# A graph network's dense phase: another order of work in 14 of its steps, deviations on another engine for six blocks, one copy from another bank

### Which function is being tuned?

```python
x = layernorm(x + sigmoid(gcn(gcn(x, W1, b1), W2, b2)))    # two graph convolutions
x0 = x
for l in range(4):                                         # four gated steps
    m = x @ weight[l]
    agg = segment_sum(m[src], dst)                         # zero for most nodes
    r, z = sigmoid(i_r + h_r), sigmoid(i_z + h_z)          # i_* of agg, h_* of x
    n = tanh(i_n + r * h_n)
    x = (1 - z) * n + z * x
out = layernorm(x0 + x + x0)
```

### Which lines change?

Halves 7 to 20 get lists of their own on TensorE, ScalarE and VectorE (`grouped_half`): the same instructions in another order. GpSimd gathers a group's edge records (`first_record`) ahead of the rows of its own nodes (`first_own`). For blocks 1 to 6 the reciprocal deviation of the normalisation is no longer a power on GpSimd but a square root on ScalarE with a reciprocal and one correcting step on VectorE. In the short halves the third staged copy goes through `MG` instead of `MU`, and some waits and places move with it.

```diff
@@ -696,9 +704,9 @@
             if kind == 0:
                 first_rows(i, j)
             elif kind == 1:
+                first_record(i, j)
+            else:
                 first_own(i, j)
-            else:
-                first_record(i, j)
     def second_rows(i, j0, j1):
         if i == 0 and j0 == 0:
...
+        if d + 1 < D and d + 1 not in BY_TABLE:
             norms(d + 1)
         transfers(at + AHEAD, at + EACH)
...
+    def grouped_half(d):
+        i, h, h2 = hop1(d), hT[d % 2], hT[(d - 1) % 2]
+        pe.wait_ge(x1_ready, d + 1)
+        reset(d, 0, x1T)
+        pe.wait_ge(sig_ready, d + 2)
+        pe.wait_ge(e_ready[2], d - 1)
+        back(MU, xT, JD, sb_filled)
+        new(d, 0, x1T)
+        if i is not None:
+            first_by(i)
+        update(d, 0, x1T)
+        pe.wait_ge(h_ready, done(d - 2, 3))
+        pe.wait_ge(u_ready, d + 2)
+        back(MU, h, JD, t_filled[3])
+        pe.wait_ge(h_ready, done(d - 1, 1))
+        reset(d, 1, h2)
+        pe.wait_ge(v_ready, d - 1)
+        back(MU, h2, JD, t_filled[1])
+        new(d, 1, h2)
+        update(d, 1, h2)
+        pe.wait_ge(e_ready[1], d)
+        pe.wait_ge(ld_xr[d % 2], 16 * (d // 2 + 2))
+        turn(MU, xr[d % 2], JD, xt_filled)
+        pe.wait_ge(h_ready, done(d, 0))
+        reset(d, 2, h)
+        if i is not None:
+            first_own(i)
+        pe.wait_ge(xT_ready, d + 3)
+        back(MU, h, JD, t_filled[0])
+        update(d, 2, h)
+        new(d, 2, h)
+        if i is not None:
+            first_out(i)
+        pe.wait_ge(h_ready, done(d - 1, 2))
+        new(d, 3, h2)
+        pe.wait_ge(xn_ready, d + 2)
+        pe.wait_ge(e_ready[0], d + 1)
+        turn(MU, xn, JD, x1_filled)
+        reset(d, 3, h2)
+        pe.wait_ge(x1_ready, d + 2)
+        first_layer(zmm_filled)
+        update(d, 3, h2)
+        pe.wait_ge(sig_ready, d + 3)
+        back(MU, h2, JD, t_filled[2])
+        if hop1(d + 1) is not None:
+            first_turned(hop1(d + 1))
     for d in range(KEPT + 1):
+        if d in GROUPED:
+            grouped_half(d)
+            continue
...
             first_layer(zmm_filled)
         if odd:
             pe.wait_ge(h_ready, done(d - 1, 2))
-            if d + 2 < D:
-                pe.wait_ge(sig_ready, d + 3)
-            elif d + 1 < D:
-                pe.wait_ge(x1_ready, d + 2)
-            elif d < D:
-                pe.wait_ge(e_ready[0], d + 1)
+            if d < D:
+                for k, signal, first in ((1, g_ready, 1), (0, agg_ready, NC + 1), (3, hE_ready, 1)):
+                    if hop2(d, k) is not None:
+                        pe.wait_ge(signal, first + hop2(d, k))
             else:
                 pe.wait_ge(e_ready[1], d)
-            back(MU, h2, JD, t_filled[2])
+            back(MG if d < D else MU, h2, JD, t_filled[2])
     def rows_in(q):
...
+    def deviations_P(c):
+        act.wait_ge(eps_P, c + 1)
+        act.wait_ge(nmr_P, c)
+        n = columns_P(c)
+        nc.scalar.activation(sdP[:, 0:n], agP[:, 0:n, 1], ACT.Sqrt).then_inc(sd_P, 1)
...
-        nc.scalar.activation(flat(stg[n % 2][:, :, :]), MU[:, :], ACT.Identity).then_inc(e_ready[k - 1], 1)
+        of = MG if k == 3 and KEPT < d < D else MU
+        nc.scalar.activation(flat(stg[n % 2][:, :, :]), of[:, :], ACT.Identity).then_inc(e_ready[k - 1], 1)
...
+    def turned_messages(i):
+        act.wait_ge(m_filled, i + 1)
+        if i:
+            act.wait_ge(zD_filled, i)
+        w = blocks_c(i) * P
+        nc.scalar.activation(mT[:, 0:w], MG[:, 0:w], ACT.Identity).then_inc(mT_ready, 1)
+    def grouped_half(d):
+        i, k = hop1(d), hop1(d + 1)
+        if i is not None:
+            turned_messages(i)
+        norm2(d - 4, 0)
+        reset(d, 0)
+        norm2(d - 4, 1)
+        tanh(d, 0)
+        if k is not None:
+            messages(k, 0)
+        update(d, 0)
+        reset(d, 1)
+        staged(d, 2)
+        if k is not None:
+            own_rows(k, 0)
+        tanh(d, 1)
+        turned(d + 2)
+        update(d, 1)
+        reset(d, 2)
+        norm1(d + 1, 0)
+        if k is not None:
+            messages(k, 1)
+        staged(d, 1)
+        update(d, 2)
+        norm1(d + 1, 1)
+        tanh(d, 2)
+        x1(d + 1)
+        reset(d, 3)
+        sig(d + 2)
+        tanh(d, 3)
+        update(d, 3)
+        staged(d, 3)
+        if k is not None:
+            own_rows(k, 1)
     for d in range(KEPT + 1):
+        if d in GROUPED:
+            grouped_half(d)
...
+        if d + 1 in BY_TABLE:
+            deviations_P(d + 1)
...
+    def variances_P(c):
+        dve.wait_ge(ln1.aggr, c + 1)
+        if c >= 4:
+            dve.wait_ge(ln2.aggr, c - 3)
+        n = 2 * JD if c >= 4 else JD
+        V.tensor_scalar(agP[:, 0:n, 1], agP[:, 0:n, 1], EPS, None, ALU.add).then_inc(eps_P, 1)
+    def scales_P(c):
+        dve.wait_ge(sd_P, c)
+        dve.wait_ge(xn_ready, c)
+        if c >= 5:
+            dve.wait_ge(o_ready, c - 4)
+        n = 2 * JD if c >= 4 else JD
+        rs, of = rsP[:, 0:n], sdP[:, 0:n]
+        chain(V.reciprocal(rs, of))
+        chain(V.tensor_tensor(of, rs, rs, ALU.mult))
+        chain(V.tensor_tensor(of, of, agP[:, 0:n, 1], ALU.mult))
+        chain(V.tensor_scalar(of, of, -0.5, 1.5, ALU.mult, ALU.add))
+        V.tensor_tensor(rs, rs, of, ALU.mult).then_inc(rstd_P, 1)
+        dve.wait_ge(rstd_P, c + 1)
+        V.scalar_tensor_tensor(out=nmP[:, 0:n], in0=agP[:, 0:n, 0], scalar=-1.0, in1=rs,
+                               op0=ALU.mult, op1=ALU.mult).then_inc(nmr_P, 1)
     def u(e):
         dve.wait_ge(sb_filled, e + 1)
         if e:
...
+    def grouped_half(d):
+        k, b = hop1(d), hop1(d - 1)
+        if k is not None:
+            dve.wait_ge(mT_ready, k + 1)
+            segment(k, k, mT, k * JC * P)
+        gates_in(d, 0)
+        stats1(d + 1)
+        residual(d - 2)
+        moved(d, 0)
+        aggr(ln1, d + 1, JD, nmr_P, d + 1)
+        gated(d, 0)
+        gates_in(d, 1)
+        new_state(d, 0)
+        if k is not None:
+            zs_rows(k)
+        dve.wait_ge(v_ready, d - 1)
+        stats(ln2, d - 2, vO[(d - 2) % 3], 0, JD, JD)
+        if b is not None:
+            zD_scaled(b)
+        moved(d, 1)
+        if k is not None:
+            own(k)
+        gated(d, 1)
+        new_state(d, 1)
+        gates_in(d, 2)
+        if k is not None:
+            zD_rows(k)
+        moved(d, 2)
+        gated(d, 2)
+        gates_in(d, 3)
+        new_state(d, 2)
+        aggr(ln2, d - 2, JD, nmr_P, d + 2)
+        moved(d, 3)
+        gated(d, 3)
+        new_state(d, 3)
+        u(d + 2)
     for d in range(KEPT + 1):
         even, odd = d < D, 1 <= d <= D
+        if d in GROUPED:
+            grouped_half(d)
+            if d == max(FIRST) - 1:
+                tables()
+            continue
         if d == 0:
             u(1)
```

More of the change, by code:

```diff
@@ L110, in gcn_resnorm_ggnn_resnorm @@
     H2 = max(FIRST) + 2
+    GROUPED = range(min(FIRST), max(FIRST) + 1)
     assert H2 + 2 * (NC - 1) + 4 <= D + 1
@@ L259, in gcn_resnorm_ggnn_resnorm @@
         eps_P, rstd_P, nmr_P = sem("eps_ready_P"), sem("rstd_ready_P"), sem("nmr_ready_P")
+        BY_TABLE = range(1, 7)
+        sdP = sb("sdP", [P, 2 * JD])
+        sd_P = sem("sd_ready_P")
         eps_G, rstd_G, nmr_G = sem("eps_ready_G"), sem("rstd_ready_G"), sem("nmr_ready_G")
@@ L685, in first_record @@
                         pool.wait_ge(s_recsc[a], 16 * NT // 2)
+                if i >= 2 and j == 0:
+                    pool.wait_ge(ms_ready, i - 1)
                 gather(recS, rec[:, :], srcI, i * JC + j, 1, s_recg[i % 2], i * JC + j)
@@ L726, in _ @@
                     second_rows(m, 7, JC)
-                if d + 1 < D:
+                if d + 1 < D and d + 1 not in BY_TABLE:
                     norms(d + 1)
@@ L949, in _ @@
                     new(d, 0, x1T)
-                i = hop1(d)
-                if i is not None:
-                    first_by(i)
                 if d < D:
@@ L965, in _ @@
                     new(d, 1, h)
-                if i is not None:
-                    first_own(i)
                 if 1 <= d <= D:
@@ L1001, in _ @@
                     back(MU, h, JD, t_filled[0])
-                if i is not None:
-                    first_out(i)
                 if d < D:
@@ L1048, in _ @@
                     pe.wait_ge(sig_ready, d + 2)
-                    pe.wait_ge(e_ready[2], d - 1)
+                    if d == KEPT + 1:
+                        pe.wait_ge(e_ready[2], d - 1)
                     back(MU, xT, JD, sb_filled)
@@ L1062, in _ @@
                         pe.wait_ge(u_ready, d + 2)
+                    elif d < D:
+                        pe.wait_ge(x1_ready, D)
                     else:
-                        pe.wait_ge(e_ready[2], d - 1)
+                        pe.wait_ge(e_ready[0], D)
                     back(MU, h2, JD, t_filled[1])
@@ L1073, in _ @@
                     turn(MU, xr[d % 2], JD, xt_filled)
+                if d > KEPT + 1:
```

(21 more changed lines are left out.)

### Where does the old version spend its time?

One profiled execution on the slowest core, in us unless ns is written; L12 is line 12 of the kernel. 1 busy time (PEld: TensorE's weight loads), 2 busy tenths in 40 slices (PEclk: granted clock), 3 DMA queues, 4 the chain that ended last, 5 costly groups with the idle time before them and its releaser, 6 DMA issues. The chain is left out here.

```text
span 2414.3 us, 28704 instructions
## 1 busy us (share of the span) xinstructions
PE 2203.7 (91%) x8302; PEld 1192.5 (49%) x8302; DVE 2007.3 (83%) x4009; ACT 1672.2 (69%) x2556; POOL 1372.9 (57%) x1237
## 2 busy tenths in 40 slices
PE   5888999989999999999998898889999999988993
PEld 3444555545555555555554554444554545543441
DVE  4667789878899999999998888767778788789995
ACT  3567787877877888888887877765445445447664
POOL 3788788887871344444442343217707727737776
PEclk8989999999999999999999999999999999999997
DMA  4224445545453444444444433233323333354321
GB/s 128 93 79 134 151 145 179 163 147 164 143 178 125 157 141 151 155 155 153 150 153 147 163 126 130 106 130 95 93 85 94 93 90 103 89 158 121 99 82 54
DMA packets 220718, 307.94 MB, mean 128 GB/s; under 512 B 29476, under 2 KB 157210, under 8 KB 220306
## 3 DMA queue, kind: packets, MB, share of 16 engines
q1 hardware_dynamic: 187842, 255.66, 31.2%
q0 software_dynamic: 31360, 50.38, 8.6%
q10 hardware_dynamic: 1360, 0.07, 0.0%
HBM read 126.92 MB, written 180.36 MB: 127 GB/s over the span
## 5 line engine op out<-in xcount | busy, mean ns | idle before, releaser
L817 PE MATMUL pU<-hT,whT 128*128 128x512 f32 x1608 | 762.9, 608 | 70.9 <-ACT zS L1184 60.3
L817 PEld LDWEIGHTS pU<-hT,whT 128*128 128x128 f32 x1608 | 290.2, 193 | 378.5 <-issue 319.1
L1184 ACT ACTIVATE rS<-pU,brz 128x1024 f32<-128x1024 f32 (+2 forms) x309 | 289.4, 937 | 185.6 <-PE pU L1155 109.7
L1184 ACT ACTIVATE zS<-pU,brz 128x1024 f32<-128x1024 f32 (+2 forms) x309 | 286.6, 928 | 41.5 <-PE pU L817 27.4
L1566 DVE SCALAR_TENSOR_TENSOR rS<-pU,b,rS 128x1024 f32<-128x1024 f32 x183 | 233.5, 1276 | 60.5 <-ACT rS L1184 32.9
L630 POOL TENSOR_SCALAR rsP<-agP 128x16 f32<-128x16 f32 (+1 forms) x49 | 44.3, 905 | 413.4 <-DVE agP L1548 368.3
L817 PE MATMUL pU<-x1T,whT 128*128 128x512 f32 x588 | 272.5, 593 | 0.0
L1575 DVE TENSOR_TENSOR dS<-hT,rS 128x1024 f32<-128x1024 f32 x134 | 163.6, 1221 | 94.8 <-ACT rS L1197 94.0
L1582 DVE TENSOR_TENSOR dS<-dS,zS 128x1024 f32<-128x1024 f32 x183 | 223.2, 1219 | 22.4 <-ACT zS L1184 7.5
L1197 ACT ACTIVATE rS<-rS,b 128x1024 f32<-128x1024 f32 x183 | 209.4, 1144 | 40.6 <-DVE rS L1566 39.0
L1482 ACT ACTIVATE rS<-rS,b 128x512 f32<-128x512 f32 (+1 forms) x126 | 90.0, 714 | 201.8 <-DVE rS L1968 160.9
(11 more groups left out here) (238 smaller groups left out, 4466.7 us busy)
## 6 DMA issues: line engine op xcount, KB each, us to landing
tx<-stg SPq DMA_DIRECT2D x147, 512.0 KB, 2.8
xr<-in_x_dram SPq DMA_DIRECT2D x49, 512.0 KB, 3.8
tx<-xn SPq DMA_DIRECT2D x49, 512.0 KB, 3.0
xf<-tx SPq DMA_DIRECT2D x36, 512.0 KB, 4.3
out_dram<-vO SPq DMA_DIRECT2D x36, 512.0 KB, 5.2
tx<-stg SPq DMA_DIRECT2D x72, 256.0 KB, 2.2
xr<-tx SPq DMA_DIRECT2D x26, 256.0 KB, 3.1
xd_d<-hE SPq DMA_DIRECT2D x12, 512.0 KB, 5.8
```

The source lines that it names most:

```text
L817: ins = nc.tensor.matmul(to[:, b * 512:(b + 1) * 512], whT[:, c * P:(c + 1) * P], h[:, b * 512:(b + 1) * 512], start=True, stop=True)
L1184: return nc.scalar.activation(to, of, ACT.Sigmoid, bias=bias)
```

### How long did it take before?

| what | value |
|---|---|
| median of three runs | 2416.19 us |
| the profiled execution's own time, and its span | 2416.14 us, 2414.3 us |
| busy over the span: TensorE, VectorE, ScalarE, GpSimd | 2203.7 (91%), 2007.3 (83%), 1672.2 (69%), 1372.9 us (57%) |
| one gate of 1024 columns on TensorE (four passes) | 1.88 us |
| one VectorE operation of 128x1024 | 1.22 to 1.28 us |
| one reload of ScalarE's function table | 1.283 us |
| ScalarE's staging copies (`stg<-pM`, x147): idle before them over the whole span | 85.7 us, of which 85.0 us behind TensorE's transposes into pM |

### What did the forecast say?

The prediction took VectorE and TensorE to share the limit in halves 7 to 20, and a wait for GpSimd's normalisation to lie on the path in halves 1 to 6. Gains of 14, 7 and 5 us made 26 us: 2390 us, range 2370 to 2416.

### Did it help?

Change in run time: -2.4%.

The changed kernel takes 2358.59 us (median of four runs, 2355.73 to 2359.30) against 2415.83 us for the kernel before: a ratio of 0.976, with a 95% interval of 0.9743 to 0.9777. The forecast was 2390 us and its range ended at 2370 us, so the gain of 57 us is more than twice the 26 us forecast.

The account below looks back on a forecast made before the run.

Parts of the forecast that it names:

- the 14 halves with lists of their own: Halves 7 to 20: new order fills VectorE's waits, about 1.5 us in each of 13 halves with edge work; counted 14 us.
- the short halves: Twelve short halves: the third copy no longer waits for pM's turn, at 0.6 us per copy; counted 5 us.
- the term for the early halves: Halves 1 to 6: removing ScalarE's 23.9 us wait for GpSimd's normalisation, less the new way's costs; counted 7 us gained.
- a cut of 5 us: Halves 7 to 20: some 19 us from following the lists, counted as 14 us because every list has little slack.
- The price that the prediction took off: Halves 1 to 6: two 1.28 us table reloads, a square root, seven small VectorE operations, later result; 7 of 23.9 us kept.
- The mechanism that it named: Halves 7 to 20: segment scan and other edge operations stand where VectorE waited; with split normalisations, about 1.5 us per half.
- The limit: Halves 7 to 20: VectorE and TensorE share it, busy 33.4 and 35.1 of 37.0 us; only 3.6 us can go.
- The way to the other side: Grouped halves: tight lists make each operand 1 us late, reloads eat the early gain; 2426 us; slower had chance 0.15.

### Why was the prediction wrong?

The direction was right and each part of the change gained; each term of the sum was too small, and the range, which reached down to 2370 us only, was too high. The measured 2358.59 us is 57 us less than before. In the profiled executions the 14 halves with lists of their own gained 30.1 us (forecast 14), halves 1 to 6 gained 20.8 us (forecast 7) and the short halves 7.3 us (forecast 5); half 0 lost 1.2 us.

The main cause of the gain is the new order of work in the 14 halves: 22.1 us from the three lists and 8.0 us from the order of GpSimd's gathers. The steps that failed, by size, are the term for the early halves, where the wait alone was taken for the gain, which missed 13.8 us; the order of the gathers, which the sum put at nothing and which was worth 8.0 us; and a cut of 5 us from a count that was already too low.

- **The early halves: the wait alone was taken for the gain.** The prediction saw ScalarE wait 23.9 us for GpSimd's normalisation, with TensorE waiting behind it, and counted 7 us for taking it away. With the deviations moved and nothing else changed, these halves fell from 215.73 to 194.78 us. Two things were not seen.
  - Why the normalisation came late. GpSimd had 21 transfers and a normalisation to issue in each half and never waited for VectorE: its list was the pace. With 56 scatters left out and the normalisations left on GpSimd, these halves took 185.41 us. Halves 1 to 4 alone fell by 31.6 us then, more than the whole wait of 23.9 us.
  - What such a wait does to TensorE. After 5.15 us of idle time behind one late gate, its granted clock was at the lower level, 0.50 or 1.2 GHz, and a gate took 3.75 us instead of 1.88. Over halves 1 to 6 the same 633 matmul instructions were busy 184.35 us before and 177.20 us after, at a mean granted clock of 0.92 and 0.97. So 7.2 of the 20.8 us are TensorE's own busy time.

  The price that the prediction took off, 16.9 us or 2.8 us in a half, was real: there are two reloads of 1.28 us in a half, with TensorE waiting 1.51 and 1.33 us behind them, and at the upper clock level a half stayed 3.7 us longer than without the scatters, which bounds it from above. It was taken off a gain that was counted too small.
- **The reordered halves: the count and its cut.** The prediction followed one half through its new lists, got 1.5 us less, 19 us in all, and then took off 5 us "since every list now has little slack". The lists alone, with the gathers' order undone, gained 22.1 us. A half with edge work fell from 37.14 to 35.18 us, and three of them to 34.03 or 34.04. The mechanism that it named, a segment scan that fills VectorE's wait, is nearly half of it: with the scan put back a half took 36.04 us. There the cost showed as TensorE waiting 2.0 us for the scan's sum.
- **What the count left out.** GpSimd gathers records ahead of own rows, and the prediction gave that no price. With the old order its list stood still for up to 6 us until ScalarE had read older own rows, and everything behind it came late. Undoing just that order cost 8.0 us in these halves.
- **The limit was misread.** TensorE's 35.1 busy microseconds of a 37 us half were taken as work. The same matmuls were booked as 34.26 us after, at the same granted clock, and as 34.03 us in the three shortest halves. What fits is that the rest had been stalls inside the pipeline: before, TensorE's weight loads waited 0.8 to 1.0 us four times in a half behind copies and sums. One wait behind a copy was put back, at a cost of 0.2 us in a half, and the scan put back brought one behind a sum; the others were not tried.
- **The short halves.** Forecast 5 us, from an average wait of ScalarE's staged copies over the whole kernel; measured 7.3 us. That wait shrank by only 4.1 us there, so the sum named at most a part of the mechanism. The bank was not tried apart from the waits that moved with it.
- **The way to the other side**, three tight lists in a circle of waits at 2426 us, did not occur. Two halves did get longer. In half 0 the same 60 matmul instructions were busy 20.83 us instead of 18.22, at a mean granted clock of 0.79 instead of 0.87; why it was lower is open. Half 13, without edge work, went from 38.18 to 39.82 us, with ScalarE waiting 6.4 us for GpSimd's normalisation; with the segment scan put back it took 37.24 us, and why is open too.

A theory formed after the result fell as well: that GpSimd's full list also paced halves 7 to 17. With the six normalisations back on GpSimd, the reordered halves took 487.14 us, as after the change. In that run halves 1 to 6 took 207.75 us, 8 us less than before, but in an execution 7.6 us shorter than the run's median. The order of the gathers does not explain it, for with the old order and the deviations moved these halves were as short as after (194.78 and 194.95 us).

### What carries over to other kernels?

When an engine's result comes late, look at that engine's own waits first: one that waits for nobody and only issues may be the pace, and a result taken off its list no longer comes late. Then look at what a wait on the path does to TensorE behind it, for here a lower granted clock followed, and TensorE's longer busy time was 7.2 of the 20.8 us. A count of a new order made by following the lists deserves its full number unless a row says what to take off, and every part of the change needs a term in the sum. Busy time of pipelined matmuls is no floor, and the length of a wait is no price: taking away 23.9 us of waits early on gave 20.8 us although the new way has its own price, while one wait put back later cost less than half of what it lasted.

### What did the runs show of the hardware?

On ScalarE's own list the two reloads of its tables took what they last and no more: the square root starts 1.30 us after the first reload's start. The Trainium skill's page "ScalarE: Activation LUTs" (section "What ACT_TABLE_LOAD costs") gives about 1283 ns for the load, which agrees with the 1.28 us here, and a drain of about 1380 ns on top. The trace shows no such drain: the reload starts 0.01 us after the sigmoid before it ends, and the square root 0.02 us after the reload.

TensorE's granted clock differed between neighbouring halves of one kernel. In the changed kernel with the old order of gathers, halves 2 to 5, of 109 matmul instructions each, took 35.20, 33.00, 35.25 and 33.00 us at a mean granted clock of 0.90, 1.00, 0.90 and 1.00. In the first two of them TensorE had stood idle for the same 1.51 and 1.33 us before the matmuls where they parted; what decided it is open.

The kernel with the normalisations back on GpSimd spread from 2369.14 to 2377.30 us over four runs, wider than the kernel after (2355.73 to 2359.30 us); why was not looked into.
